# Value sums copied out of PSUM by ScalarE at a change of query block, and a one-input column maximum

### What does this kernel compute?

```python
q = neuron_states @ Wq.T
k = neuron_states @ Wk.T
v = neuron_states @ Wv.T
mask = adjacency.T
scores = jnp.where(mask, q @ k.T, NEG)
attn = jax.nn.softmax(scores, axis=1)
attn = jnp.where(mask, attn, 0.0)
return attn @ v
...
x = x + _L1_gnn_ref(h, adj, L1_gnn_Wq, L1_gnn_Wk, L1_gnn_Wv)
```

### What does the change do?

`column_max` becomes a reduction over a rearranged view of `run_max`. A new `drain` on ScalarE copies the sums into `out_sb` and the denominators into `den_raw`, after the third probabilities of a block; PE waits for `drained` in place of `out_ready`. `finish` moves from the front of step 3 to its end and reads the copies, but after the last block it reads `acc` as before.

```diff
             def column_max(i):
                 dve.wait_ge(maxed, (i + 1) * (STEPS - 1))
-                nc.vector.tensor_tensor(col_max, run_max[:, 0], run_max[:, 1], ALU.max).then_inc(colmax_ready, 1)
+                nc.vector.tensor_reduce(col_max, run_max.rearrange("p u i -> p i u"), axis=AX.X,
+                                        op=ALU.max).then_inc(colmax_ready, 1)
...
-            def finish(i):
-
-                dve.wait_ge(pv_done, (i + 1) * STEPS)
-                order.mark(nc.vector.tensor_scalar(den, acc[:, :, D], 1e-30, None, ALU.max))
+            def finish(i, sums, values):
+
+                order.mark(nc.vector.tensor_scalar(den, sums, 1e-30, None, ALU.max))
                 order.wait()
                 order.mark(nc.vector.reciprocal(rden, den))
                 dve.wait_ge(x1_loaded, 16 * (i + 1))
                 order.wait()
                 for e in range(E):
-                    last = nc.vector.scalar_tensor_tensor(out_sb[:, e, :], acc[:, e, 0:D], rden[:, e:e + 1],
+                    last = nc.vector.scalar_tensor_tensor(out_sb[:, e, :], values[:, e, 0:D], rden[:, e:e + 1],
                                                           x1_in[:, e, :], ALU.mult, ALU.add)
                 last.then_inc(out_ready, 1)
...
-                if finishes:
-                    finish(i - 2)
                 if g is 0:
...
                     running_max(i, g)
+                if finishes:
+                    dve.wait_ge(drained, i - 1)
+                    finish(i - 2, den_raw, out_sb)
...
-            finish(NB - 1)
+            dve.wait_ge(pv_done, NB * STEPS)
+            finish(NB - 1, acc[:, :, D], acc)
...
+            def drain(i):
+                act.wait_ge(pv_done, (i + 1) * STEPS)
+                act.wait_ge(x1_loaded, 16 * (i + 1))
+                nc.scalar.copy(out_sb, acc[:, :, 0:D])
+                nc.scalar.copy(den_raw, acc[:, :, D]).then_inc(drained, 1)
+
             def query_block(i, loads=True, more=True):
                 for r in range(4):
+                    if i is not 1 and r == 3:
+                        drain(i - 2)
                     probs(i, r, r)
...
                 if last_acc:
-                    pe.wait_ge(out_ready, i - 1)
+                    pe.wait_ge(drained, i - 1)
```

More of the change, by code:

```diff
@@ L177, in two_layers @@
         max_col = carve([E], F32, 4)
+        den_raw = carve([E], F32, 4)
         den = carve([E], F32, 4)
@@ L210, in two_layers @@
             "diag_ready", "max_spread", "shifted", "exp_done", "p_ready"))
-        flipped, pv_done, out_ready = sem("flipped"), sem("pv_done"), sem("out_ready")
+        flipped, pv_done, drained, out_ready = sem("flipped"), sem("pv_done"), sem("drained"), sem("out_ready")
         block = ctx.enter_context(nc.Block())
```

### What did one profiled run look like?

How to read it: one execution, slowest core, us unless ns; L and a number is a source line. 1 busy time by engine, 2 the same in 40 slices (tenths; PEclk the granted TensorE clock), 3 DMA queues, 4 the chain that set the end, 5 groups by cost and what they waited for, 6 DMA issues and landing times.

```text
span 1193.1 us, 22042 instructions
## 1 busy us (share of the span) xinstructions
PE 1095.3 (92%) x8124; PEld 787.4 (66%) x8124; DVE 967.0 (81%) x1063; ACT 375.9 (32%) x439; POOL 404.9 (34%) x202
## 2 busy tenths in 40 slices
PE   5578898988989889989999999999999999999998
PEld 5576786877868665446656656656656656656677
DVE  8977787697876726999899899889889989989860
ACT  4401223122231222133233333333333333333364
POOL 3653022020120201044444344344334334334465
PEclk8698999999999999999999999999999999999999
DMA  8354444354443331200020020020020020010000
GB/s 291 88 94 107 124 114 117 107 124 125 109 121 89 91 104 36 88 27 27 18 80 26 18 79 26 18 79 26 18 79 26 18 79 26 18 62 26 1 36 18
DMA packets 115294, 82.34 MB, mean 69 GB/s; under 512 B 69616, under 2 KB 102512, under 8 KB 115248
## 3 DMA queue, kind: packets, MB, share of 16 engines
q1 hardware_dynamic: 77616, 51.00, 16.6%
q10 hardware_dynamic: 37104, 28.84, 7.5%
q0 software_dynamic: 528, 1.84, 0.5%
HBM read 52.30 MB, written 12.58 MB: 54 GB/s over the span
## 4 chain that ended last, share of the span: by engine, by line
PE 74%; DVE 11%; issue 9%; POOL 2%; DMA 2%; DVEq 1%; ACT 1%; ACTq 0%; POOLq 0%
PE ps L961 21%; PE ps L813 18%; PE ps L976 8%; PE ps L978 8%; PE ps L977 8%; PE ps L837 4%; PE ps L856 4%; DVE region L533 2%; PE ps L887 2%; PE ps L876 2%; DVE region L568 1%; DMA region<-in_adj 1%; DVE region L525 1%; DVE region L547 1%; POOL region L325 1%
## 5 line engine op out<-in xcount | busy, mean ns | idle before, releaser
L360 POOL TENSOR_TENSOR region<-region 128x1024 f16<-128x1024 f32 x128 | 292.1, 2285 | 433.2 <-ACT region L772 433.1
L976 PE MATMUL ps<-v_hi,region 128*128 (+1 forms) x1024 | 282.5, 276 | 17.2 <-DVE region L580 17.2
L813 PE MATMUL ps<-region 128*128 128x256 fp8e4 (+1 forms) x2304 | 247.1, 273 | 51.4 <-DMA region<-region 22.3
L978 PE MATMUL ps<-v_hi,region 128*128 (+1 forms) x1024 | 282.2, 276 | 0.0
L977 PE MATMUL ps<-v_lo,region 128*128 (+1 forms) x1024 | 281.5, 275 | 0.0
L961 PE MATMUL ps<-region,kT_hi 128*128 (+1 forms) x1024 | 265.6, 381 | 4.4 <-DVE region L533 4.4
L771 ACT ACTIVATE region<-region 128x1024 f16 (+1 forms) x128 | 135.2, 1056 | 425.8 <-DVE region L568 416.5
L813 PEld LDWEIGHTS ps<-region 128*128 128x128 f16 x2304 | 216.3, 103 | 80.2 <-issue 43.5
L547 DVE TENSOR_TENSOR region<-region 128x1024 f32<-128x1024 f32 x112 | 193.5, 1728 | 22.4 <-DVE region L533 20.0
L533 DVE SCALAR_TENSOR_TENSOR region<-region,ps 128x512 f32 (+2 forms) x256 | 165.3, 681 | 37.4 <-DVE region L525 23.7
L961 PEld LDWEIGHTS ps<-region,kT_hi 128*128 (+1 forms) x1024 | 99.9, 98 | 108.7 <-DVE region L533 6.2
(11 more groups left out here) (88 smaller groups left out, 807.5 us busy)
## 6 DMA issues: line engine op xcount, KB each, us to landing
region<-in_adj SPq DMA_DIRECT2D x32, 512.0 KB, 3.9
region<-in_adj ACTq DMA_DIRECT2D x64, 256.0 KB, 3.0
x_scratch<-region ACTq DMA_DIRECT2D x8, 512.0 KB, 2.6
q_scratch<-region ACTq DMA_DIRECT2D x8, 512.0 KB, 4.1
region<-q_scratch SPq DMA_DIRECT2D x8, 512.0 KB, 4.4
region<-x_scratch SPq DMA_DIRECT2D x8, 512.0 KB, 3.3
out<-region SPq DMA_DIRECT2D x8, 512.0 KB, 2.7
region<-in_x ACTq DMA_DIRECT2D x7, 512.0 KB, 3.3
```

The lines of the kernel that those rows point to most:

```text
L360: nc.gpsimd.tensor_tensor(p_lo[:, slot], p_f[:, slot % 2], p_hi[:, slot], ALU.subtract).then_inc(p_ready, 1)
L813: nc.tensor.matmul(agg[par][:, d, cols], half[:, c * E + t, d * P:(d + 1) * P], picked8[:, par, 2 * c + t // 2, cols, t % 2], start=(c == ...
L976: nc.tensor.matmul(acc[:, e, 0:D + 1], hi, v_hi[:, tile, 0:D + 1], start=first, stop=False)
L978: last = nc.tensor.matmul(acc[:, e, 0:D + 1], lo, v_hi[:, tile, 0:D + 1], start=False, stop=final)
```

### How long did it take before?

| | before |
|---|---|
| median of 3 runs | 1195.37 us |
| the profiled execution | 1194.97 us |
| its span | 1193.1 us |
| PE busy | 1095.3 us (92%) |
| VectorE (DVE) busy | 967.0 us (81%) |
| ScalarE (ACT) busy | 375.9 us (32%) |
| GpSimd (POOL) busy | 404.9 us (34%) |
| chain that ended last | PE 74%, DVE 11%, issue 9% |

### Faster or slower?

New time over old: 1.0041, so close to no change.

The changed kernel takes 1201.34 us (median of 20 runs), the kernel before 1196.33 us in as many: ratio 1.0041, 95% interval 1.0032 to 1.0051. It is slower by about 5 us, outside the range of 1181.5 to 1195 us that was forecast. The profiled execution has a span of 1199.5 us.

The account below looks back on a forecast made before the run. The prediction took PE and VectorE as nearly full at a change of block, with VectorE limiting any gain. Terms of -1.0 - 0.8 + 0.8 = -1.0 us per block gave -6.5 us, hence 1189 us, 8 in 10 between 1181.5 and 1195.

Parts of the forecast that it names:

- VectorE bounds the change of block: At a change of query block VectorE runs almost without a gap, so it limits what removing a PE wait gains.
- the sum: Per query block: -1.0 us column maximum, -0.8 us PE, +0.8 us division, together -1.0 us; -6.5 us over six or seven blocks.
- The column maximum falls from 2.50 to about 1.2 us: VectorE, change of block: the reduction does not wait for GpSimd; about 1.0 of 1.3 us lies on the chain, seven blocks.
- The division stretches by up to 1.6 us: VectorE, behind step 3: two operands read from SBUF beside GpSimd may lengthen the 2.0 us division by up to 1.6 us.
- the easier flip behind it repays half: VectorE, behind the moved division: an easier mask flip should repay about half the stretch of up to 1.6 us.
- the strongest way to slower: Divisions wait for GpSimd each time and push later running maxima into new waits: 1 us net per block, 1202 us; slower 0.09.
- the credit to PE: PE at the accumulators: the copy removes a wait of about 2.5 us, of which about 0.8 us per block is gained.
- In the last block the copy comes about 1.3 us late: Last block: the copy behind the third exponentials frees the accumulators about 1.3 us late, cancelling its gain there.

### Why was the prediction wrong?

The kernel became slower because the division, moved to the end of step 3 and reading SBUF, runs into the subtraction with which GpSimd forms the low half of that step's probabilities, and because the delay then brings the running maximum of step 4 to the start of GpSimd's next subtraction. VectorE loses 3.90 us to GpSimd in these two steps instead of 1.99 us, in most blocks, and VectorE's string of instructions sets the period of a block, from one column maximum to the next: 91.05 us against 89.70 us. With the division put back in front of step 3, and everything else of the change kept, the kernel took 1192.5 us instead of 1201.3 us; by the ratios to the kernel before, 1.0041 and 0.9973, that is about 8 us.

- **VectorE bounds the change of block, and a wait taken from PE is worth only what VectorE lets it keep.** The rule was right, the number put on it was the first step that failed: the sum gave PE 0.8 us a block, and it kept nothing. With the column maximum alone PE still waited 17.2 us for the division, with the copy and the division in front it did not, and both kernels had a period of 89.11 us. PE then waits for the masks at the scores.
- **The column maximum falls from 2.50 to about 1.2 us, and 1.0 us of that lies on the chain.** The operation takes 1.24 us, as forecast, and does not wait though GpSimd is at work (957.95 us, GpSimd from 957.49 to 959.91 us). But the mask flip behind it (VectorE's inversion of the mask bits) does: 1.08 us instead of the 0.42 us that it takes undisturbed. So 0.6 us a block is gained, not 1.0 us. The kernel with this part alone took 1190.6 us, 0.42% less.
- **The division stretches by up to 1.6 us, and the easier flip behind it repays half.** The sign was right and the size near: the stretch is 1.94 us, the flip repays 0.81 us, net +1.13 instead of +0.8 us. But the reason given, two operands in SBUF, pointed at the four divisions, and these took 1.67 us as before. What waited was the clamp in front of them, which bounds the four denominators from below and reads one operand.
- **The second step that failed: a later collision stood in the sum at nothing.** The prediction named "later running maxima into new waits" as the strongest way to slower, at 1202 us, close to what came, but left it out of the sum. The running maximum of step 4 went from 2.41 to 3.19 us, 0.78 us. By these traces a block changes by -0.60 + 1.94 - 0.81 + 0.78 = +1.31 us, measured +1.35 us; the sum was -1.0 us. Of the 2.31 us between the two, 0.80 are the credit to PE, 0.78 this maximum, 0.40 the column maximum and 0.33 the division.
- **In the last block the copy comes about 1.3 us late.** PE's wait at the accumulators there is 3.4 us instead of 2.2 us, 1.2 us more, as forecast.

The source of the operands is only half of the cause. With the denominators put into PSUM, the clamp fell to 0.15 us and the divisions rose from 1.67 to 3.13 us: 1198.3 us. With the division in front of step 3, all of it read SBUF and nothing waited, because the running maximum before it had already waited for GpSimd to end. The time of the collision decides. When a copy of four elements on ScalarE made GpSimd start steps 4 and 8 about 0.2 us later, the running maximum of step 4 took 1.22 us, and the kernel took 1193.3 us although the clamp still took 2.09 us. There the delay of the division is repaid by the flip (0.81 us) and by the maximum (2.41 - 1.22 = 1.19 us).

The Trainium skill, "SBUF — State Buffer", section "SBUF: two separate sides", says that VectorE and GpSimd share one pair of ports, that whichever instruction starts first holds it for its whole length, and that the other is blocked entirely; on VectorE's side it names operations in a two-port mode, or with two SBUF inputs where GpSimd's operation reads SBUF, as the subtraction here does. The traces agree for two inputs: the same maximum takes 3.19 us when it starts 0.01 us behind GpSimd and 1.23 us when it starts 0.02 us ahead, and then GpSimd takes 3.20 us. The clamp has one input, and no run here shows in which mode it ran.

TensorE's granted clock is a rival for part of the measured times. It fell to 0.50, the lower of its two levels (1.2 GHz), for a few microseconds at a time, and its mean over an execution differs between the kernels (medians 0.964 for the changed kernel, 0.9665 for the kernel before); within each kernel a lower mean goes with a longer time. It does not explain the loss. Among executions with a mean of 0.968 the changed kernel took 1199.2 us (median of 2), the kernel before 1195.0 (5), with the division put back in front 1193.5 (2) and with the column maximum alone 1190.9 (2): 4.2 us slower than before instead of about 5. Nor does it move the period of the changed kernel: three blocks with such a stretch took 91.04, 91.05 and 91.06 us, one without 91.05 us, as it should be where VectorE sets the period. In the faster kernels such a stretch does show: with GpSimd delayed it goes with blocks of about 90 us instead of 89.17.

Two things stay open. The kernel with the copies and the division in front took about 1.9 us more than that with the column maximum alone, at the same period, and the intervals of the two ratios overlap. In the traces the whole difference lies behind the last column maximum, 65.1 us to the end of the span against 61.0 us; up to there the former is 2.7 us ahead. Behind it PE waits 1.2 us more at the accumulators, but the clock was also lower, 0.83 against 1.00 over the first 20 us, so it is not shown what the late copy costs. The same caution holds for the column maximum alone: before the change that last part took 65.4 us, at a clock of 0.83, so some of the 5 us of gain is the clock. And the copies without the new column maximum were not run; their cost is the difference of runs.

### What carries over to other kernels?

Where two engines are both full, taking a wait from one only moves it: ask whose string of instructions has no gaps, and count the change there. When work of VectorE moves in time or from PSUM to SBUF, lay its new place beside GpSimd's instructions, and follow the delay on to the next instruction that can collide, because here a start 0.01 us later cost the whole of GpSimd's instruction, about 2 us. Moving what collides can be worth more than making it shorter: with the place in the order put back the kernel took 1192.5 us, with a tiny delay on ScalarE 1193.3 us, and with the clamp made short 1198.3 us.

### What did the runs show that I had not expected?

- Size is no protection: a clamp of 128x4 elements that takes 0.16 us undisturbed took 2.09 us behind GpSimd.
- Not every operation within SBUF waits. The reciprocal of 128x4 took 0.18 us in the middle of GpSimd's subtraction (978.73 us, with the denominators in PSUM), and so did the one-input column maximum its normal 1.24 us.
- A race of 0.01 to 0.02 us between GpSimd's subtraction and VectorE's running maximum came out the same way in five blocks in a row and the other way in the sixth, a difference of 1.96 us in one instruction. So a kernel's time can rest on a margin that no one set.
